# Causal mask of three attentions: one product of 256 columns for both diagonal blocks of a head

**Profile.** How to read it: one execution, slowest core, us unless ns; L and a number is a source line. 1 busy time by engine, 2 the same in 40 slices (tenths; PEclk the granted TensorE clock), 3 DMA queues, 4 the chain that set the end, 5 groups by cost and what they waited for, 6 DMA issues and landing times. The chain is left out here.

```text
span 3082.2 us, 43080 instructions
## 1 busy us (share of the span) xinstructions
PE 2590.6 (84%) x14448; PEld 1902.8 (62%) x14448; DVE 1809.3 (59%) x4135; ACT 1311.6 (43%) x3605; POOL 446.4 (14%) x392
## 2 busy tenths in 40 slices
PE   7988999889999999998698868766666664999997
PEld 5665544357776777677576656554444443877876
DVE  4565233445464546455645756657777774777777
ACT  4663455534442444243322123146766662322322
POOL 2440000000000000000122000035656640000000
PEclk9998999989999999999799989888888875999999
DMA  4002000000000000000100000010000003000000
GB/s 149 9 8 83 1 0 0 0 35 1 3 3 3 0 3 3 3 0 17 75 0 0 0 0 0 0 50 5 3 3 7 3 1 134 1 0 0 0 0 27
DMA packets 18736, 48.79 MB, mean 16 GB/s; under 512 B 3184, under 2 KB 15216, under 8 KB 17008
## 3 DMA queue, kind: packets, MB, share of 16 engines
q1 hardware_dynamic: 18672, 47.98, 4.1%
HBM read 39.59 MB, written 2.10 MB: 14 GB/s over the span
## 5 line engine op out<-in xcount | busy, mean ns | idle before, releaser
L1900 ACT ACTIVATE l3a_pr<-psum,l3a_nm 128x128 f32<-128x128 f32 (+1 forms) x512 | 205.8, 419 | 91.4 <-DVE l3a_nm L2006 91.3
L1221 POOL TENSOR_TENSOR l1f_acc<-l1f_t 128x512 f32<-128x512 f32 x4 | 6.3, 1573 | 1333.5 <-DVE l1f_t L1284 1333.5
L108 DVE TENSOR_TENSOR x_sb<-psum,x_sb 128x512 f32 (+2 forms) x48 | 41.6, 867 | 253.5 <-PE psum L950 135.5
L757 DVE TENSOR_TENSOR l0f_hg<-l0f_sq,psum 128x512 f32<-128x512 f32 x128 | 87.8, 688 | 151.1 <-ACT l0f_sq L689 148.4
L995 ACT ACTIVATE l1a_pr<-psum,l1a_nb,l1a_rq 128x128 f32<-128x128 f32 (+1 forms) x256 | 127.2, 509 | 85.1 <-DVE l1a_nb L1048 85.1
L2213 PE MATMUL psum<-l3f_x_hi,l3f_w_hi 128*128 x384 | 154.3, 402 | 6.9 <-DVE l3f_w_lo L2296 6.9
L2260 ACT ACTIVATE l3f_sg<-psum 128x512 f32<-128x512 f32 x96 | 57.3, 597 | 240.5 <-PE psum L2216 240.5
L1920 ACT ACTIVATE l3a_pr<-l3a_pr,l3a_nb,l3a_rec 128x128 f32<-128x128 f32 (+1 forms) x256 | 119.4, 542 | 82.9 <-DVE l3a_nb L2024 82.9
L2214 PE MATMUL psum<-xT,l3f_w_hi 128*128 x384 | 153.0, 398 | 0.0
L2215 PE MATMUL psum<-l3f_x_hi,l3f_w_lo 128*128 x384 | 152.1, 396 | 0.0
L1763 PE MATMUL psum<-cf_sb,l3a_pr 128*128 128x128 f32 x384 | 77.1, 323 | 84.3 <-ACT l3a_pr L1920 84.3
(11 more groups left out here) (421 smaller groups left out, 6966.5 us busy)
## 6 DMA issues: line engine op xcount, KB each, us to landing
w_l3f_all<-l3f_all_dram SPq DMA_DIRECT2D x1, 9216.0 KB, 25.7
w_l0f_w<-l0f_w_dram SPq DMA_DIRECT2D x2, 2048.0 KB, 10.2
w_l1f_all<-l1f_all_dram SPq DMA_DIRECT2D x1, 2560.0 KB, 8.7
x_sb<-x_dram SPq DMA_DIRECT2D x1, 2048.0 KB, 8.3
l0a_xc<-xT SPq DMA_DIRECT2D x8, 256.0 KB, 2.5
w_l1a_q<-l1a_q_dram SPq DMA_DIRECT2D x1, 2048.0 KB, 8.6
w_l1a_k<-l1a_k_dram SPq DMA_DIRECT2D x1, 2048.0 KB, 13.5
w_l1a_v<-l1a_v_dram SPq DMA_DIRECT2D x1, 2048.0 KB, 16.2
```

Source lines behind the costliest of these rows:

```text
L1900: last = nc.scalar.activation(pr[:, r, a, g, k], S[:, g, k], ACT.Exp, bias=nm[:, i % 2, g, t:t + 1], accum_out=sums[:, r, a, g, t:t + 1])
```

**Old kernel.**

- median of three runs: 3083.65 us
- lowest and highest: 3077.35 and 3083.89 us
- profiled execution, its own time: 3084.0 us
- its span: 3082.2 us
- mean granted TensorE clock: 0.930
- TensorE busy: 2590.6 us (84%)
- TensorE weight loads: 1902.8 us (62%)
- VectorE busy: 1809.3 us (59%)
- ScalarE busy: 1311.6 us (43%)
- GpSimd busy: 446.4 us (14%)

**Reference program.**

```python
q = (x @ Wq.T).reshape(B, T, H, hd)
k = (x @ Wk.T).reshape(B, T, H, hd)
v = (x @ Wv.T).reshape(B, T, H, hd)
q = _rmsnorm(q, gq)
k = _rmsnorm(k, gk)
...
scores = jnp.einsum('bhqd,bhkd->bhqk', q, k) * scale
q_idx = jnp.arange(T)[:, None]
k_idx = jnp.arange(T)[None, :]
mask = k_idx > q_idx
scores = jnp.where(mask[None, None], -jnp.inf, scores)
attn = jax.nn.softmax(scores.astype(jnp.float32), axis=-1).astype(q.dtype)
out = jnp.einsum('bhqk,bhkd->bhqd', attn, v)
```

**Patch.** The two mask products of a head become one. Its output is a view of the bank that takes the first 128 columns of each half, and its moving operand is the same mask read twice. In the first and the fourth attention nothing else changes. In the second, each mask product stood right behind the score product whose block it masks; now both heads' four score products come first, and the two mask products behind them. There only the first product of a bank carries `start=True`, as in the other two attentions.

```diff
+def diagonals(bank):
+
+    return bank.rearrange("p (t k) -> p t k", t=TT)[:, :, 0:P]
...
@@ first attention @@
                     for g in range(G):
-                        for t in range(TT):
-                            last = mm(S[:, g, 2 * t * P:(2 * t + 1) * P], c["idb"], c["maskb"], start=False, stop=(t == TT - 1))
+                        last = mm(diagonals(S[:, g, :]), c["idb"], bc(c["maskb"], 1, TT), start=False, stop=True)
                         if g % 2 == 1:
                             last.then_inc(s_ps, 1)
...
@@ second attention @@
                             h = 2 * n + i
                             for t in range(TT):
                                 mm(S[n % 2][:, i, t * P:t * P + (t + 1) * P], qT[:, h, t * P:(t + 1) * P], kT[:, h, 0:(t + 1) * P],
-                                   start=True, stop=False)
-                                last = mm(S[n % 2][:, i, 2 * t * P:(2 * t + 1) * P], c["idb"], c["maskb"], start=False, stop=True)
+                                   start=(t == 0), stop=False)
+                        for i in range(2):
+                            last = mm(diagonals(S[n % 2][:, i, :]), c["idb"], bc(c["maskb"], 1, TT), start=False, stop=True)
                         last.then_inc(s_ps, 1)
...
```

**Forecast.** It took TensorE to bound the second attention; 8.5 us there plus 1 us from the first and fourth made 9.5 us, from 3083.65 to about 3074 us, range 3066 to 3083.

**After the run.** Change in run time: -0.32%.

| | before | changed |
|---|---|---|
| median | 3079.25 us (22 runs) | 3070.01 us (22 runs) |
| lowest to highest | 3070.35 to 3089.95 us | 3058.32 to 3083.64 us |
| ratio, 95% interval | | 0.9968 [0.9955, 0.9980] |
| profiled execution, its span | 3082.2 us | 3070.2 us |
| mean granted clock | 0.930 | 0.930 |

A forecast was written before the change was run, and what follows sets the result against it.

The forecast's parts named there:

- the second attention carries the gain: Second attention: 0.13 us saved in each of 64 calls, 8.5 us of the 9.5 us sum.
- TensorE bounds it there: Second attention: TensorE busy 732 of 780 us, with no idle time between score products and the transposes behind them.
- the gain comes from steps from an fp32 product to a bf16 one, 0.045 us each: Second attention: of the masks' 0.39 us a call, about 0.18 goes on four changes from fp32 to bf16 products.
- one such step of 0.045 us stays behind the change: Second attention: masks behind all scores leave one change of kind instead of four, so masks cost 0.26 us for 0.39.
- a call saves 0.13 us: Second attention: two masks of 256 columns at 0.107 us and one change of kind, 0.26 us instead of 0.39.
- all 64 calls save it: Second attention: the 0.13 us is saved 64 times, 8.5 us.
- VectorE has room to follow: Second attention: VectorE waits 0.39 us for these masks, so it can follow when they end earlier.
- the first and the fourth attention give 1 us: First and fourth attention: at most 0.03 us a call, 3 us; counted as 1 us, as maxima and exponentials also bind.
- a mask of 256 columns written to two blocks might run at half its pace: All three attentions: masks at 0.21 us would lose some 45 us, giving about 3128 us; chance of slower 0.09.

**Why the prediction was right, and which of its steps were not.**

**Main cause.** In the second attention TensorE is the bound for most of the time. It works in 64 calls there, eight for each of 8 sequences, and a call makes the score and mask products of two heads. Three times in a call a bf16 mask of 128 columns, which streams for 0.056 us, stood ahead of an fp32 score product whose weights take 0.110 us to load (the distance from that load to the next; a single record of it lasts 0.192). The load starts only with the mask, so the array waited 0.054 us each time. The change leaves no short mask ahead of a score product. The time from one call's start to the next, the pitch, fell from 3.670 to 3.496 us: of these 0.174 us the three waits are 0.160, the masks' own time 0.006 (0.224 to 0.218), and a shorter first transpose 0.006. A sequence that no clock drop hits fell from 34.88 to 33.85 us, 8.2 us for eight, and the kernel's time by the ratio 0.9968 [0.9955, 0.9980]. The stall can be read in the kernel before (timeline, start us, us, engine, line; PEld are weight loads):

```profile
1219.17 0.22 PE L916 MATMUL psum<-cb_sb 128*128 128x128 bf16 x1
1219.17 0.30 PEld L914 LDWEIGHTS psum<-l1a_kT,l1a_qT 128*128 128x128 f32 x2
1219.22 0.65 PE L914 MATMUL psum<-l1a_kT,l1a_qT 128*128 128x256 f32 x2
1219.49 0.10 PEld L916 LDWEIGHTS psum<-cb_sb 128*128 128x128 bf16 x1
...
1219.71 0.22 PE L916 MATMUL psum<-cb_sb 128*128 128x128 bf16 x1
```

The load of the score product starts together with the mask ahead of it (1219.17). The product is recorded from 1219.22, when the mask has passed, and reaches the next mask only at 1219.71, 0.49 us later, where a value product with the same columns takes 0.43. The records hide the wait inside the product that suffers it.

In the Trainium skill, the page "TensorE: Matmul & The Clock Gate", section "LDWEIGHTS (loading the stationary operand)", gives P / 1.2 ns for a load of P columns, an estimate of 107 ns for 128. The trace agrees for a product's fp32 weights, 110 ns from load to load, but not for a transpose's, 62 ns. In the Trainium skill, the same page, section "Weight-path perf modes — Fast Weight Load (FWL) and DoubleRow", has the load about twice as fast for weights of 128 columns that aren't FP32. The trace agrees: at most 56 ns for the bf16 identity, since short masks in a row follow each other at 56 ns.

Point by point:

- **That the second attention carries the gain: right, and that TensorE bounds it there: right in about six of a sequence's eight calls.** With the first and the fourth attention alone changed, the kernel took 1.0008 [0.9996, 1.0021] of the time before.
- **That the gain comes from steps from an fp32 product to a bf16 one, 0.045 us each: wrong.** The sum had found 0.18 us in a call beyond the masks' own columns, and divided it by the four steps into a mask. In truth 0.16 us belonged to three steps out of a mask into a score product, about 0.054 us each, and most of the rest was the masks' own, 0.224 us for four where 0.21 had been read. With the masks merged but each left right behind its own head's scores there are two steps into a mask in a call, and the pitch was 3.498 us, no stall at all. With one mask of a call widened to 256 columns ahead of a score product the steps stay four and 128 columns more are streamed, and the pitch stayed at 3.670 us.
- **That one such step of 0.045 us stays behind the change, and a call saves 0.13 us: mis-sized.** No wait stays, and a call saves 0.174 us.
- **That all 64 calls save it: mis-sized the other way.** In a sequence, 1.03 us is 0.174 us in about six of its eight calls. From the second call to the third nothing is saved (3.66 us in both kernels), since the third call's score products wait for ScalarE's exponentials, and this wait grew from 14.0 to 15.7 us over the eight sequences. From the fourth to the fifth nothing is saved either, since there TensorE waits for VectorE's copies and now only waits longer. The kernel before, then the changed one, at that place of a sequence:

```profile
1213.12 1.01 PE L925 MATMUL psum<-cf_sb,l1a_pr 128*128 128x128 f32 x6 [0.55 <-DVE l1a_pt L1064]
```

```profile
1203.44 1.01 PE L930 MATMUL psum<-cf_sb,l1a_pr 128*128 128x128 f32 x6 [0.72 <-DVE l1a_pt L1069]
```

  The wait grows from 0.55 to 0.72 us, by just what TensorE had gained. The two errors of size nearly cancel: 64 times 0.13 is 8.3 us (put at 8.5 in the prediction), and 47 times 0.174 is 8.2. That the sum for this attention came out is luck in part.
- **That VectorE has room to follow: right.** Its wait for the masks fell from 0.39 to 0.22 us in a call and is still there.
- **That the first and the fourth attention give 1 us: too much.** The masks of a call in the first are 10 ns shorter, and a sequence is as long as before (27.31 us, 27.29 before); the fourth took 550.9 us, 550.8 before.
- **That a mask of 256 columns written to two blocks might run at half its pace: it doesn't.** It takes 0.109 us, as a mask of 256 columns in one piece does. (The loss reckoned for that case, 0.08 us in 64 calls and 0.4 in 96, adds up to 43.5 us, not to 45.)

The sum of 9.5 us lies beside a measured 9.9 us by the ratio; the trace accounts for 8.2 of them where no clock drop interferes. The rest lies within the ratio's interval, 6.2 to 13.9 us. The time of 3074 us is 4 us above the measured 3070.01, since it was reckoned from 3083.65 us, the median of three runs, where 22 runs gave 3079.25.

**What the change in words did, and what did it.** Merging two masks of 128 columns into one of 256 and moving the masks behind all scores came together, and each alone removes the stalls. With the masks of 128 columns only moved the pitch is 3.507 us and the kernel's ratio 0.9979 [0.9964, 0.9994]; with the masks only merged it is 3.498 us; with both, 3.496. It isn't the number of instructions or of columns that counts: four short masks in a row take 0.224 us, two long ones 0.218.

**What to carry to other kernels.**

Where TensorE is the bound, look at what stands ahead of each fp32 product: if that streams for less than the product's weights take to load (here 0.056 us against 0.110), the difference is lost each time, and a longer stream there is free until it reaches the load (0.109 us cost nothing). Merge short bf16 products into longer ones, or gather them in one place with a transpose behind them: the two gave 3.498 and 3.507 us a call where before it was 3.670. Compare the distance from start to start with that of the same shape elsewhere in the trace, since no row shows this wait as idle time, and look for the lost time behind the short matmul, not ahead of it.

**What the runs showed of the hardware that was not expected.**

- The fp32 weights of a transpose load faster than those of a product of the same 128x128 shape: 140 ns a record against 192, and 62 ns against 110 to the next load. So a short mask costs 0.054 us ahead of a product and 0.006 ahead of a transpose.
- Adding to columns of PSUM that the product directly ahead has written costs nothing: with each head's merged mask right behind its score products the pitch was within 0.002 us of the changed kernel's.
- Executions of one kernel differ in how long TensorE is granted only 1.2 GHz, and where. Within the span that was 434.5 us in the kernel before and 396.0 in the one with two of a call's four masks widened to 256 columns in place, whose profiled execution had a span of 3069.7 us with a steady part that is slower by 0.047 us in a call; its median of ten was 3080.18 us. The fourth attention alone took 540.7 to 542.8 us in four of the eight profiled executions (167 to 180 us of it at 1.2 GHz) and 550.8 to 551.0 in the other four (191 to 194 us), whichever masks it had. That is as much as the whole gain of this change, so a single span is no measure for it, but the pitch is.
